# A mixture-of-experts stage on one core: the expert number read at another place in TensorE's queue, and the eight PSUM banks divided in another way

## The chip, the cores and the metric

The kernel runs on one core of a Trainium2 chip. The metric is the device time of one execution in microseconds; the time of a version is the median of its runs. A core has TensorE (PE, with its weight loads as PEld), VectorE (DVE), ScalarE (ACT), GpSimd (POOL) and SyncE (SP). Each works through its own instruction queue in order and meets the others only at semaphores.

## What is computed

An attention block over 4 x 512 tokens of width 128 comes first, and then a feed-forward block in which each token goes through a shared expert and through the two of eight experts that its router picks. Only the second block is touched by the change. Cut to what matters:

```python
def _L0_ffn_ref(x, ln_scale, ln_bias, gate_w, Wg, Wu, Wd, sWg, sWu, sWd):
    ...
    xf = x.reshape(-1, H)                       # 2048 x 128
    ...
    tk_probs, tk_idx = jax.lax.top_k(probs, TOP_K)
    ...
    out = _swiglu(xf, sWg, sWu, sWd)            # silu(x @ wg) * (x @ wu) @ wd
    for e in range(NUM_EXPERTS):
        out = out + w[:, e:e + 1] * _swiglu(xf, Wg[e], Wu[e], Wd[e])
    return out.reshape(B, S, H)
x = x + _layernorm(_L0_attn_ref(_layernorm(x, axis=-1), ...), axis=-1)
x = x + _layernorm(_L0_ffn_ref(_layernorm(x, axis=-1), ...), axis=-1)
return x
```

## The kernel before

The 2048 tokens are 16 tiles (`NT`) of 128 rows. Attention, router and layer norms run in slots; every engine has a function `body(k)` with its work of slot k, and the semaphores carry the order. As a token's two experts become known, GpSimd scatters its row into a DRAM buffer `xsD`, sorted by expert. That gives at most 39 blocks (`NB`) of 128 rows, each of one expert. Which expert a block has is known only on the chip: VectorE works it out (`block_map`) into the integers `e_int` (expert of a block) and `row_int` (first row of a block) and then raises `s_map_done`, once after each.

The expert stage is one loop of steps i = 0 to 56 in each engine. Step i starts item i: items 0 to 15 are the 16 tiles through the shared expert, item 16 + b is block b through its own expert. The last attention slots are spread over the first 8 steps (`tail_slots`). Operands are held as a high and a low part, so a product takes several matmuls. An item passes these points, each in its engine's queue:

- `gate_up(i)` on TensorE: three matmuls of 512 columns into a gate bank (lines 1515 to 1517). For a block, the weights are sliced out of `wx` by the expert number, which TensorE reads with `value_load` out of SBUF into a register (line 1509), behind a wait for the low part of the block's rows, `s_xbl`.
- `silu(i)` on ScalarE (line 1223), `hidden(i)` on VectorE (`hb`, line 931).
- `hidden_back(i)` on TensorE, one step later: two transposes of `hb` into a turn bank (line 1524). Then `hidden_high` on ScalarE (`hTh`, 1229) and `hidden_low` on VectorE (`hTl`, 935).
- `down(i)` on TensorE, two steps after the gate: four matmuls (line 1536). `results(i)` on VectorE adds the halves (line 944) and, for a block, GpSimd scatters the result to DRAM (line 700).

The rows of block b are fetched by SyncE (line 530) into one of six buffers `xg`. In step b + 14 TensorE transposes them (`rows_back`, line 1495), ScalarE makes the high part (`xbh`, 1235) and VectorE the low part (`xbl`, 949), and then the scatter's goals (985). The rows of blocks 0 and 1 are both done in step 15. `gate_up` of block b is in step b + 16.

So TensorE's queue holds in step i, in this order: gate of i, turning of i - 1, down of i - 2, rows of block i - 14. VectorE's holds `hb` of i, `hTl` of i - 1, result of i - 2, `xbl` of block i - 14, goal. Of the eight PSUM banks two are gate banks, two turn banks, two down banks, and two (`pv_ps`, `m_ps`) take transposed rows by turns.

Of the kernel before, what the change touches and what calls it, by code (L numbers as in the profile page):

```python
# [7 lines left out]
ALU = mybir.AluOpType  # L8
# [8 lines left out]
P = 128  # L17
# [49 lines left out]
def build(nc, x, ident, wq, wk, wv, bq, bk, bvt, wo, bo, w1, b1, w2, b2, relb, onehot,  # L67
# [8 lines left out]
    with ExitStack() as ctx:  # L76
# [645 lines left out]
        def _(ve):  # L722
# [203 lines left out]

            def hidden(i):
                ve.wait_ge(s_sl, i + 1)
                if i >= 2:
                    ve.wait_ge(s_ht, i - 1)  # L930
                ve.tensor_tensor(hb[:, i % 2], sl[:, i % 2], bank[i % 2][:, INTER:2 * INTER], ALU.mult).then_inc(s_hb, 1)  # L931

            def hidden_low(i):
                ve.wait_ge(s_hh, i + 1)
                ve.tensor_tensor(hTl[:, i % 2], bank[2 + i % 2][:, 0:INTER], hTh[:, i % 2].bitcast(F32), ALU.subtract).then_inc(s_hl, 1)  # L935

            def results(i):
                ve.wait_ge(s_y_mm, i + 1)
                y_ps = bank[4 + i % 2]
# [7 lines left out]
            def rows_low(b):  # L947
                ve.wait_ge(s_xbh, b + 1)
                ve.tensor_tensor(xbl[:, b % 3], (pv_ps, m_ps)[b % 2][:, 0:P], xbh[:, b % 3].bitcast(F32), ALU.subtract).then_inc(s_xbl, 1)
# [57 lines left out]
            for i in range(NT + NB + 2):  # L1007
# [7 lines left out]
                if i == NT - 1:  # L1015
                    rows_low(0)
                    rows_low(1)
                    goals(0)
                    goals(1)
                elif NT <= i < NT + NB - 2:  # L1020
# [45 lines left out]
        def _(ac):  # L1066
# [151 lines left out]

            def silu(i):
# [3 lines left out]
                ac.activation(sl[:, i % 2], bank[i % 2][:, 0:INTER], ACT.Silu).then_inc(s_sl, 1)  # L1223

            def hidden_high(i):
# [3 lines left out]
                ac.activation(hTh[:, i % 2], bank[2 + i % 2][:, 0:INTER], ACT.Copy).then_inc(s_hh, 1)  # L1229

            def rows_high(b):
# [3 lines left out]
                ac.activation(xbh[:, b % 3], (pv_ps, m_ps)[b % 2][:, 0:P], ACT.Copy).then_inc(s_xbh, 1)  # L1235
# [6 lines left out]
            for i in range(NT + NB + 1):  # L1242
# [5 lines left out]
                if i == NT - 1:  # L1248
                    rows_high(0)
                    rows_high(1)  # L1250
                elif NT <= i < NT + NB - 2:
# [14 lines left out]
        def _(pe):  # L1266
# [222 lines left out]
            def rows_back(b):  # L1489
                pe.wait_ge(xg_in[b % XG], 16 * (b // XG + 1))  # L1490
                if b >= 2:
                    pe.wait_ge(s_xbl, b - 1)
                elif b == 0:
                    pe.wait_ge(s_pv_ev, NT)
                pe.transpose((pv_ps, m_ps)[b % 2][:, 0:P], xg[:, b % XG, 0:D], ident_s[:]).then_inc(s_xt, 1)

            def gate_up(i):
# [4 lines left out]
                else:  # L1502
                    b = i - NT
                    pe.wait_ge(s_xbl, b + 1)
                    if b == 0:
                        pe.wait_ge(s_map_done, 2)
# [121 lines left out]
```

## Time and profile before

| | us |
|---|---|
| median of 3 runs (420.42 to 420.96) | 420.65 |
| the profiled execution, its own time | 421.2 |
| its span | 419.4 |
| of the span: attention, router and the first steps of the loop, up to the first block's gate | 313.6 |
| first gate of a block to last gate of a block (39 gates, 38 steps) | 67.1 |
| from there to the end (last results, scatter, fetch, layer norm, output) | 38.7 |

The profile is of one execution. A row of the timeline has start, length, engine, line and operation, with out<-in by the program's names; in brackets stands how long the engine was idle before and what released it. The rows of TensorE's queue proper (PEldq) are instructions that its sequencer executes itself: register work, and waits for semaphores. Only the row's length is executed work; the wait before it shows as a gap. A row's busy share alone does not say what bounds the stage.

### The profile page before, as it was taken

The numbers are of one execution on the slowest core, as the hardware profiler recorded it, in microseconds if no ns is written. First come the engines' busy times: TensorE is split into PE (matmuls) and PEld (weight loads), VectorE is DVE, ScalarE is ACT, GpSimd is POOL, SyncE is SP. The second block draws the span as 40 slices with busy tenths as digits, with TensorE's granted clock in tenths as the row PEclk, the third lists the DMA queues.
The fourth block names the chain that finished last, engine by engine and source line by source line (L and its number), as shares of the span: only waits on it lengthen the run. The fifth ranks groups of instructions, "written<-read, shape, count | busy, mean of one in ns | idle before, by whom it ended". The sixth has DMA issues, their size and how long they took to land.

```text
span 419.4 us, 7633 instructions
## 1 busy us (share of the span) xinstructions
PE 319.4 (76%) x1995; PEld 143.3 (34%) x1995; DVE 314.0 (75%) x769; ACT 246.6 (59%) x506; POOL 207.0 (49%) x337
## 2 busy tenths in 40 slices
PE   4498669888898889888888889658689999996000
PEld 1232111112222223222232223346467777774000
DVE  3779773688898999989999872345878777776591
ACT  2454333677787877777777879724345555554041
POOL 5263000012456476785767748885802555555153
PEclk9979787999999999999999999967999999999555
DMA  7579893448484744756638252653211222211702
GB/s 173 106 200 173 237 279 77 107 110 207 104 201 87 173 93 86 198 98 157 124 79 212 59 172 63 179 164 90 75 52 52 77 78 76 78 60 38 206 28 73
DMA packets 119897, 51.37 MB, mean 122 GB/s; under 512 B 81936, under 2 KB 112912, under 8 KB 119856
## 3 DMA queue, kind: packets, MB, share of 16 engines
q1 hardware_dynamic: 116048, 45.88, 46.2%
q0 software_dynamic: 2272, 4.67, 3.3%
q10 hardware_dynamic: 1536, 0.34, 0.4%
q8 instruction: 18, 0.29, 0.3%
q14 instruction: 23, 0.19, 0.1%
HBM read 23.97 MB, written 26.76 MB: 121 GB/s over the span
## 4 chain that ended last, share of the span: by engine, by line
PE 40%; DVE 27%; issue 12%; DMA 8%; ACT 6%; POOL 4%; SPq 2%; POOLq 0%; ACTq 0%; DVEq 0%
DVE nmx L888 13%; PE pv_ps L1476 9%; PE pair L1515 4%; PE pair L1425 4%; PE pair L1381 4%; PE pair L1536 3%; PE pair L1517 3%; PE pair L1516 3%; DVE arena L910 2%; PE m_ps L1308 2%; PE pair L1524 2%; DVE hb L931 2%; ACT sl L1223 2%; DMA attD<-arena 2%; DMA arena<-biasF 1%
## 5 line engine op out<-in xcount | busy, mean ns | idle before, releaser
L888 DVE TENSOR_REDUCE nmx<-pair 128x2 f32<-128x1024 f32 x128 | 154.7, 1217 | 30.7 <-PE pair L1381 30.1
L1213 ACT ACTIVATE arena<-pair 128x1024 f32<-128x1024 f32 x86 | 86.3, 1018 | 33.2 <-PE pair L1425 32.1
L1425 PE MATMUL pair<-stQ,stK 50*128 50x512 bf16 x256 | 50.8, 395 | 16.7 <-DVE nmx L888 14.4
L1381 PE MATMUL pair<-stK,stQ 48*128 48x512 bf16 x256 | 52.0, 403 | 10.3 <-DMA stK<-stack 7.2
L700 POOL DMA_INDIRECT accD<-yb,goal x39 | 37.3, 957 | 45.2 <-DVE goal L985 42.9
L1213 ACT ACTIVATE E_late<-pair 128x1024 f32<-128x1024 f32 x42 | 42.2, 1019 | 11.8 <-PE pair L1425 11.2
L1223 ACT ACTIVATE sl<-pair 128x256 f32<-128x256 f32 x55 | 21.1, 384 | 42.8 <-PE pair L1517 41.8
L1476 PE MATMUL pv_ps<-arena,vap 128*16 128x512 f32 x344 | 46.1, 608 | 0.0
L931 DVE TENSOR_TENSOR hb<-sl,pair 128x256 f32<-128x256 f32 x55 | 23.1, 420 | 30.1 <-ACT sl L1223 28.2
L1381 PEld LDWEIGHTS pair<-stK,stQ 48*128 48x128 bf16 x256 | 12.6, 94 | 75.3 <-DVE nmx L888 32.3
L612 POOL DMA_INDIRECT xsD<-arena,dest x32 | 35.2, 1100 | 6.1 <-issue 6.1
L1536 PE MATMUL pair<-wx,hTl 128*128 (+1 forms) x110 | 34.3, 333 | 0.3 <-DVE hTl L935 0.3
L1425 PEld LDWEIGHTS pair<-stQ,stK 50*128 50x128 bf16 x256 | 12.6, 94 | 52.9 <-DVE nmx L888 35.0
L1536 PE MATMUL pair<-wx,hTh 128*128 (+1 forms) x110 | 29.4, 289 | 0.0
L659 POOL TENSOR_TENSOR sig<-zr,phalf 128x1 f32<-128x1 f32 x16 | 9.1, 567 | 38.3 <-DVE zr L916 38.2
L1229 ACT ACTIVATE hTh<-pair 128x256 fp32r<-128x256 f32 x55 | 20.9, 380 | 7.9 <-PE pair L1524 7.7
L935 DVE TENSOR_TENSOR hTl<-pair,hTh 128x256 fp32r<-128x256 f32 x55 | 23.0, 419 | 3.3 <-ACT hTh L1229 3.3
L1524 PE MATMUL pair<-ident_s,hb 128*128 128x128 f32 x110 | 22.1, 283 | 1.9 <-DVE hb L931 1.8
L1515 PE MATMUL pair<-wx,xbl 128*128 x39 | 19.3, 494 | 5.1 <-DVE hb L931 2.1
L1476 PE MATMUL pv_ps<-E_late,vap 128*16 128x512 f32 x168 | 22.1, 597 | 0.0
L1536 PEld LDWEIGHTS pair<-wx,hTl 128*128 128x128 f32 x110 | 21.6, 197 | 1.1 <-issue 0.7
L1536 PEld LDWEIGHTS pair<-wx,hTh 128*128 128x128 f32 x110 | 21.7, 198 | 0.0
(211 smaller groups left out, 641.9 us busy)
## 6 DMA issues: line engine op xcount, KB each, us to landing
xsD<-zero SPq DMA_DIRECT2D x8, 1032.0 KB, 7.6
arena<-biasF SPq DMA_DIRECT2D x16, 262.0 KB, 5.4
attD<-arena SPq DMA_DIRECT2D x16, 256.0 KB
arena<-in_wexp SPq DMA_DIRECT2D x9, 384.0 KB, 4.1
stQ<-stack SPq DMA_DIRECT2D x32, 96.0 KB, 3.3
stK<-stack SPq DMA_DIRECT2D x32, 96.0 KB, 3.4
xg<-xsD SPq DMA_DIRECT2D x39, 64.5 KB
stack<-parts SPq DMA_DIRECT2D x6, 384.0 KB, 3.3
```

Source lines behind the costliest of these rows:

```text
L612: po.indirect_dma_start(xsD, bass.IndirectOffsetOnAxis(dest[:, u, 2 * (t % 2) + c:2 * (t % 2) + c + 1], 0), xrow[:, t % 6, c, :], None).th ...
L700: po.indirect_dma_start(accD, bass.IndirectOffsetOnAxis(goal[:, b:b + 1], 0), yb[:, b % YB], None).then_inc(y_out[b % YB], 16)
L888: ve.tensor_reduce(nmx[:, t % 2, jj, :, qt], pair[score_pair(k)][:], AX.X, ALU.max, negate=True).then_inc(s_s_max, 1)
L931: ve.tensor_tensor(hb[:, i % 2], sl[:, i % 2], bank[i % 2][:, INTER:2 * INTER], ALU.mult).then_inc(s_hb, 1)
L1213: ac.activation(E[n % 6], pair[scoreT_pair(k)][:], ACT.Exp).then_inc(s_e_done, 1)
L1223: ac.activation(sl[:, i % 2], bank[i % 2][:, 0:INTER], ACT.Silu).then_inc(s_sl, 1)
L1381: mm = pe.matmul(bank[2 * score_pair(k) + half], columns(stQ[t % 4], half, jj, STACK)[:, P * qt:P * qt + P], columns(stK[t % 4], half, jj, ...
L1425: mm = pe.matmul(bank[2 * scoreT_pair(k) + half], columns(stK[t % 4], half, jj, KROWS)[:, P * kt:P * kt + P], columns(stQ[t % 4], half, jj ...
L1476: mm = pe.matmul(pv_ps[32 * j:32 * j + 16, :], vap[:, t % 2, KT * j + kt, :], E[(8 * t + 2 * kt + j % 2) % 6][:, j // 2, :], start=(kt == ...
L1515: pe.matmul(bank[i % 2][:], low, w_high, start=True, stop=False)
L1524: tr = pe.transpose(bank[2 + i % 2][:, half * P:half * P + P], hb[:, i % 2, half * P:half * P + P], ident_s[:])
L1536: mm = pe.matmul(bank[4 + i % 2][:, 0:2 * D].rearrange("p (s c) -> p s c", s=2), part[:, i % 2, half * P:half * P + P], both, start=(half ...
```

## The change

- `value_load` moves. It stood in `gate_up` of its own block, behind the wait for `s_xbl`. It is now a function `expert_of(b)`, called in step b + 15 right behind that step's gate matmuls and ahead of its `hidden_back`, and it waits for nothing (for block 0, for `s_map_done`). `gate_up` of a block now waits for `s_xbl` itself.
- The eight banks: three gate banks (0 to 2), two turn banks (3, 4), two down banks (5 and `pv_ps`), and `m_ps` alone for the rows. A gate waits for `hb` of three items back instead of two. `rows_back(b)` waits for `xbl` of block b - 1 instead of b - 2. `down(1)` waits for the last use of `pv_ps` in attention.
- The rows of block 0 are turned in step 14 and those of block 1 in step 15, one a step from the start, on TensorE, ScalarE and VectorE alike.

```diff
             def rows_back(b):
                 pe.wait_ge(xg_in[b % XG], 16 * (b // XG + 1))
-                if b >= 2:
-                    pe.wait_ge(s_xbl, b - 1)
-                elif b == 0:
-                    pe.wait_ge(s_pv_ev, NT)
-                pe.transpose((pv_ps, m_ps)[b % 2][:, 0:P], xg[:, b % XG, 0:D], ident_s[:]).then_inc(s_xt, 1)
+                if b >= 1:
+                    pe.wait_ge(s_xbl, b)
+                else:
+                    pe.wait_ge(s_xfT_ev, NT)
+                    pe.wait_ge(s_map_done, 1)
+                pe.transpose(m_ps[:, 0:P], xg[:, b % XG, 0:D], ident_s[:]).then_inc(s_xt, 1)
+
+            def expert_of(b):
+                if b == 0:
+                    pe.wait_ge(s_map_done, 2)
+                first_of[b] = pe.value_load(e_int[b:b + 1, 0:1], min_val=0, max_val=NE)
...
                     pe.wait_ge(s_xbl, b + 1)
...
-                    e = pe.value_load(e_int[b:b + 1, 0:1], min_val=0, max_val=NE)
-                    first_of[b] = e
+                    e = first_of[b]
...
-                if i >= 2:
-                    pe.wait_ge(s_hb, i - 1)
-                pe.matmul(bank[i % 2][:], low, w_high, start=True, stop=False)
+                if i >= 3:
+                    pe.wait_ge(s_hb, i - 2)
+                pe.matmul(bank[i % 3][:], low, w_high, start=True, stop=False)
...
                 tail_slots(body, 2 * i)
+                if NT <= i + 1 < NT + NB:
+                    expert_of(i + 1 - NT)
                 if 1 <= i <= NT + NB:
                     hidden_back(i - 1)
                 if i >= 2:
                     down(i - 2)
-                if i == NT - 1:
-                    rows_back(0)
-                    rows_back(1)
-                elif NT <= i < NT + NB - 2:
+                if NT - 2 <= i < NT + NB - 2:
                     rows_back(i - NT + 2)
```

TensorE's queue in the middle of the blocks, before, from the rows of block 3 to the turning: the load (TENSOR_LOAD and the two register instructions behind it) waits for `xbl` and stands ahead of the gate.

```order
L1495 MATMUL m_ps<-ident_s,xg 128x128 [waits xbl,xg_in3]
L1509 TENSOR_LOAD e_int [waits xbl]
L1509 ISA x2
L1515 ISA [waits hb]
L1515 MATMUL pair0<-wx,xbl 128x512
L1516 ISA
L1516 MATMUL pair0<-wx,xbh 128x512
L1517 MATMUL pair0<-wx,xbh 128x512
L1524 MATMUL pair1<-ident_s,hb 128x128 [waits hl,hb]
```

The same place in the changed kernel, from the rows of block 4:

```order
L1492 MATMUL m_ps<-ident_s,xg 128x128 [waits xbl,xg_in4]
L1515 ISA [waits hb,xbl]
L1515 MATMUL pair0<-wx,xbl 128x512
L1516 ISA
L1516 MATMUL pair0<-wx,xbh 128x512
L1517 MATMUL pair0<-wx,xbh 128x512
L1497 TENSOR_LOAD e_int
L1497 ISA x2
L1524 MATMUL pair1<-ident_s,hb 128x128 [waits hl,hb]
```

The load has moved from ahead of a gate to behind the gate before, its wait has become a second wait of the gate, and it now stands ahead of the turning.

VectorE's queue at the start of the blocks, before, from `hb` of item 15 to `hTl` of item 15:

```order
L931 TENSOR_TENSOR hb<-sl,pair0 128x256 [waits ht,sl]
L935 TENSOR_TENSOR hTl<-pair1,hTh 128x256 [waits hh]
L944 TENSOR_REDUCE va<-pair2 128x128 [waits y_mm]
L949 TENSOR_TENSOR xbl<-pv_ps,xbh 128x128 [waits xbh]
L949 TENSOR_TENSOR xbl<-m_ps,xbh 128x128 [waits xbh]
L985 TENSOR_TENSOR goal<-xg,dump 128x1 [waits blank,xg_in0]
L985 TENSOR_TENSOR goal<-xg,dump 128x1 [waits blank,xg_in1]
L931 TENSOR_TENSOR hb<-sl,pair0 128x256 [waits ht,sl]
```

And now, from `hTl` of item 13:

```order
L937 TENSOR_TENSOR hTl<-pair2,hTh 128x256 [waits hh]
L946 TENSOR_REDUCE va<-pair2 128x128 [waits y_mm]
L951 TENSOR_TENSOR xbl<-m_ps,xbh 128x128 [waits xbh]
L987 TENSOR_TENSOR goal<-xg,dump 128x1 [waits blank,xg_in0]
L933 TENSOR_TENSOR hb<-sl,pair0 128x256 [waits ht,sl]
L937 TENSOR_TENSOR hTl<-pair1,hTh 128x256 [waits hh]
L946 TENSOR_REDUCE va<-pv_ps 128x128 [waits y_mm]
L951 TENSOR_TENSOR xbl<-m_ps,xbh 128x128 [waits xbh]
```

The first `xbl` has moved up by one step, ahead of `hb` of item 15, and the two no longer follow on each other.

## Rows read from the trace of the kernel before

**Rows 1.** Stretches: their us, busy time by engine (instructions), granted clock, DMA share.

```profile
313.60:380.70 67.10, 63.86 (x380) 51.96 (x380) 50.87 (x189) 35.37 (x113) 32.88 (x35) 1.00 0.23 69
```

**Rows 2.** Groups by line, 313.6 to 380.7: busy us, mean ns, idle before, releaser.

```profile
L1515 PEld LDWEIGHTS pair<-wx,xbl 128*128 128x128 f32 x39 | 7.3, 186 | 10.9 <-issue 9.5
```

**Rows 3.** Timeline of two steps: gates of blocks 10, 11, 12 and what follows.

```profile
331.06 0.19 PEld L1515 LDWEIGHTS pair<-wx,xbl 128*128 128x128 f32 x1 [0.30 <-issue]
...
331.63 0.37 PEld L1524 LDWEIGHTS pair<-ident_s,hb 128*128 128x128 f32 x2
331.65 0.28 DVE L949 TENSOR_TENSOR xbl<-m_ps,xbh 128x128 fp32r<-128x128 f32 x1
...
332.06 0.38 ACT L1223 ACTIVATE sl<-pair 128x256 f32<-128x256 f32 x1 [0.75 <-PE pair L1517]
...
332.34 0.38 ACT L1229 ACTIVATE hTh<-pair 128x256 fp32r<-128x256 f32 x1
...
332.47 0.42 DVE L931 TENSOR_TENSOR hb<-sl,pair 128x256 f32<-128x256 f32 x1 [0.48 <-ACT sl L1223]
...
332.71 0.19 PEld L1515 LDWEIGHTS pair<-wx,xbl 128*128 128x128 f32 x1
...
332.81 0.42 DVE L935 TENSOR_TENSOR hTl<-pair,hTh 128x256 fp32r<-128x256 f32 x1
...
333.15 0.41 DVE L944 TENSOR_REDUCE yb<-pair 128x128 f32<-128x256 f32 x1
...
333.48 0.28 DVE L949 TENSOR_TENSOR xbl<-pv_ps,xbh 128x128 fp32r<-128x128 f32 x1
...
334.56 0.19 PEld L1515 LDWEIGHTS pair<-wx,xbl 128*128 128x128 f32 x1 [0.31 <-issue]
```

**Rows 4.** TensorE's queue, line 1509, all blocks: ns min/median/max, first to last start.

```profile
L1509 PEldq TENSOR_LOAD <-e_int x39: 302/313/533, 312.6 to 379.9; - x39
```

**Rows 5.** The same queue, 316 to 319 in two answers, block 2's gate to block 3's.

```profile
L1515 PEldq FUSED_REGOPS  x1: 46/46/46, 317.0 to 317.0; - x1
...
L1522 PEldq EVENT_SEMAPHORE  x1: 51/51/51, 317.2 to 317.2; - x1
...
L1509 PEldq TENSOR_LOAD <-e_int x1: 302/302/302, 317.9 to 317.9; - x1
...
L1515 PEldq FUSED_REGOPS  x1: 46/46/46, 318.5 to 318.5; - x1
```

**Rows 6.** Timeline, steps 15 and 16: into the blocks, with SyncE's first fetches.

```profile
307.44 1.49 SPq L530 DMA_DIRECT2D xg<-xsD  x2
...
308.62 0.39 PE L1515 MATMUL pair<-wx,xlo 128*128 128x512 f32 x1
...
310.01 0.39 PE L1515 MATMUL pair<-wx,xlo 128*128 128x512 f32 x1
...
310.60 0.41 DVE L944 TENSOR_REDUCE va<-pair 128x128 f32<-128x256 f32 x1
...
311.40 0.27 PE L1495 MATMUL pv_ps<-ident_s,xg 128*128 128x128 f32 x1
...
312.32 0.28 DVE L949 TENSOR_TENSOR xbl<-pv_ps,xbh 128x128 fp32r<-128x128 f32 x1
...
313.60 0.49 PE L1515 MATMUL pair<-wx,xbl 128*128 x1 [1.82 <-DVE xbl L949]
```

**Rows 7.** Chain of work that ended last, in order of time: one transpose of rows.

```profile
315.25 0.11 PE pv_ps L1495
```

**Rows 8.** Timeline of TensorE: two gates that follow closely, blocks 22 and 23.

```profile
352.31 0.50 PE L1515 MATMUL pair<-wx,xbl 128*128 x1 [0.27 <-DVE hb L931]
...
353.84 0.49 PE L1515 MATMUL pair<-wx,xbl 128*128 x1
```

**Rows 9.** DMA engines, 307 to 309: busy tenths in 40 slices of 0.05 us.

```profile
DMA  0000000000000000000000000000627958675210
```

**Rows 10.** Timeline of GpSimd: a scatter that waits for nothing, the last one.

```profile
386.46 0.95 POOL L700 DMA_INDIRECT accD<-yb,goal  x1 [0.30 <-issue]
```

More of the change, by code:

```diff
@@ L925, in _ @@
                 body(k)
+            up_ps, turn_ps, y_banks = bank[0:3], bank[3:5], (bank[5], pv_ps)
             def hidden(i):
@@ L930, in hidden @@
                     ve.wait_ge(s_ht, i - 1)
-                ve.tensor_tensor(hb[:, i % 2], sl[:, i % 2], bank[i % 2][:, INTER:2 * INTER], ALU.mult).then_inc(s_hb, 1)
+                ve.tensor_tensor(hb[:, i % 2], sl[:, i % 2], up_ps[i % 3][:, INTER:2 * INTER], ALU.mult).then_inc(s_hb, 1)
             def hidden_low(i):
                 ve.wait_ge(s_hh, i + 1)
-                ve.tensor_tensor(hTl[:, i % 2], bank[2 + i % 2][:, 0:INTER], hTh[:, i % 2].bitcast(F32), ALU.subtract).then_inc(s_hl, 1)
+                ve.tensor_tensor(hTl[:, i % 2], turn_ps[i % 2][:, 0:INTER], hTh[:, i % 2].bitcast(F32), ALU.subtract).then_inc(s_hl, 1)
             def results(i):
                 ve.wait_ge(s_y_mm, i + 1)
-                y_ps = bank[4 + i % 2]
+                y_ps = y_banks[i % 2]
                 if i >= NT:
@@ L948, in rows_low @@
                 ve.wait_ge(s_xbh, b + 1)
-                ve.tensor_tensor(xbl[:, b % 3], (pv_ps, m_ps)[b % 2][:, 0:P], xbh[:, b % 3].bitcast(F32), ALU.subtract).then_inc(s_xbl, 1)
+                ve.tensor_tensor(xbl[:, b % 3], m_ps[:, 0:P], xbh[:, b % 3].bitcast(F32), ALU.subtract).then_inc(s_xbl, 1)
             def block_map():
@@ L1217, in _ @@
                 body(k)
+            up_ps, turn_ps = bank[0:3], bank[3:5]
             def silu(i):
@@ L1222, in silu @@
                     ac.wait_ge(s_hb, i - 1)
-                ac.activation(sl[:, i % 2], bank[i % 2][:, 0:INTER], ACT.Silu).then_inc(s_sl, 1)
+                ac.activation(sl[:, i % 2], up_ps[i % 3][:, 0:INTER], ACT.Silu).then_inc(s_sl, 1)
             def hidden_high(i):
@@ L1228, in hidden_high @@
                     ac.wait_ge(s_y_mm, i - 1)
-                ac.activation(hTh[:, i % 2], bank[2 + i % 2][:, 0:INTER], ACT.Copy).then_inc(s_hh, 1)
+                ac.activation(hTh[:, i % 2], turn_ps[i % 2][:, 0:INTER], ACT.Copy).then_inc(s_hh, 1)
             def rows_high(b):
@@ L1234, in rows_high @@
                     ac.wait_ge(s_gu, NT + b - 2)
-                ac.activation(xbh[:, b % 3], (pv_ps, m_ps)[b % 2][:, 0:P], ACT.Copy).then_inc(s_xbh, 1)
+                ac.activation(xbh[:, b % 3], m_ps[:, 0:P], ACT.Copy).then_inc(s_xbh, 1)
             def late_high(n):
@@ L1523, in hidden_back @@
                 for half in range(2):
-                    tr = pe.transpose(bank[2 + i % 2][:, half * P:half * P + P], hb[:, i % 2, half * P:half * P + P], ident_s[:])
+                    tr = pe.transpose(bank[3 + i % 2][:, half * P:half * P + P], hb[:, i % 2, half * P:half * P + P], ident_s[:])
                 tr.then_inc(s_ht, 1)
@@ L1535, in down @@
                     for part in (hTl, hTh):
-                        mm = pe.matmul(bank[4 + i % 2][:, 0:2 * D].rearrange("p (s c) -> p s c", s=2), part[:, i % 2, half * P:half * P + P], both,
+                        mm = pe.matmul((bank[5], pv_ps)[i % 2][:, 0:2 * D].rearrange("p (s c) -> p s c", s=2), part[:, i % 2, half * P:half * P + P], both,
                                        start=(half == 0 and part is hTl), stop=(half == 1 and part is hTh))
```

19 lines of the change are left out of this document (6 added, 13 removed).

## The prediction

> **What bounds the kernel now.** I first read the busy times by stretch. Between the first and the last gate of a block lie 67.1 us and 38 steps, 1.77 us a step [rows 1]. Added up over their records, TensorE is busy for 63.9 us of that, VectorE for 50.9, at a full granted clock (1.00, the 2.4 GHz level). TensorE looks full, but its records overlap, so that number is no proof. The groups by line say more: the first weight load of a block's gate stands behind 10.9 us of idle time in 39 cases, most of it put down to "issue", which means that no engine's work released it [rows 2]. Something in TensorE's own queue holds it up.
>
> The timeline of two steps shows what [rows 3]. `xbl` of block 12 ends at 333.48 + 0.28 = 333.76 and that block's gate loads its first weights at 334.56, 0.80 later. For block 11 it is 331.93 and 332.71, 0.78. The interval is the same in long and in short steps, so the gate hangs on `xbl` with a fixed price behind it, and the queue shows the price: a TENSOR_LOAD of 0.31 us, then register instructions, about 0.6 us from the load's start to the gate's first register instruction [rows 4, 5]. The load waits for `xbl` although it reads only the expert number, which has long been there.
>
> Now the loop closes over two steps: gate of block 10 at 331.06; `silu` at 332.06 (1.00 later, when the third matmul has ended); `hb` 332.47 (+0.41); `hTl` 332.81 (+0.34); result 333.15 (+0.34); `xbl` 333.48 (+0.33), ended at 333.76 (+0.28); gate of block 12 at 334.56 (+0.80). The sum is 3.50 us for two steps, 1.75 a step. **That loop, not an engine, is the bound**; over the whole stage the step is 1.77.
>
> **The change, part by part.** *The load leaves the loop.* What remains from gate to end of `xbl` is 3.50 - 0.80 = 2.70. Behind it now come the notice of the semaphore (under 0.05: the first load starts at 312.6, where the first `xbl` ends at 312.60, [rows 4, 6]), the transposes of the next block's rows, one more semaphore wait (0.05 as recorded, [rows 5]) and the gate's register instruction (0.05): I take 0.2 in all, so 2.90 for two steps, **1.45 a step**. The loop alone would thus let a step fall from 1.77 to 1.45. Something else is late before that.
>
> *TensorE's array.* One step of the shared items without a stall is 308.62 to 310.01, 1.39 [rows 6]. A block's step has one more transpose, which the chain of work counts at 0.11 [rows 7]. So 1.50.
>
> *TensorE's queue.* The sequencer runs the load whether it waits or not, and the load blocks what is queued behind it. The work of a whole step is seen where it waited for little: from the register instruction of block 2's gate at 317.0 to that of block 3's at 318.5, 1.5 us, with a load that starts at 317.9, just behind the end of its `xbl` [rows 5]. The closest two gates, blocks 22 and 23, stand 1.53 apart [rows 8]. All of a new step's instructions are in there, but for one: a gate has two waits where it had one, and the load none where it had one that rode on the load itself. That is one more separate wait instruction, 0.05 recorded and somewhat more with what surrounds it. With 0.06 for it on top of the 1.50 to 1.53 that were seen, a step takes **1.56 to 1.59**; I take 1.56, as the closest gates may hold a little waiting. Should the extra wait be hidden, 1.53 is left.
>
> The Trainium skill bears on this price: Perfetto Trace Analysis, "Sequencer-only Instruction", says that the profiler shows only the execute phase of such an instruction and not the wait or the pushing of the semaphore. By that 51 ns is a floor, and the step would be at the upper part of my interval. The sum stays as it is, since it is made from distances between rows.
>
> *What is queued behind the moved load.* It is the turning of item i - 1, for which ScalarE's `hTh` waits, then VectorE's `hTl`, and behind that, in VectorE's queue, the result and `xbl`. Today the turning's weights load 0.57 after the gate's (331.06 to 331.63, [rows 3]). With the load in between the sequencer reaches it some 0.3 (gate's instructions) + 0.6 (load) + 0.1 (wait) = 1.0 after the gate's register instruction. If the array starts the gate at once it idles for up to 0.4. But then the turning, the down product and the rows end at 1.0 + 0.1 + 0.8 = 1.9 after it, 0.35 later than the next gate's instruction at 1.56; so that gate starts late by 0.35, and its turning's idle time shrinks to 0.1. The array is thus kept fed by its queue, at no cost beyond the sequencer's 1.56. The late gate puts about 0.25 on the loop: (2.90 + 0.25) / 2 = 1.57. The two bounds nearly meet, a second reason for 1.56 rather than 1.50.
>
> *Three gate banks.* Gates never wait for `hb` of two items back: block 10's was free long before (its `hb` ended more than a step earlier). Worth nothing either way; the loop passes through `xbl`. *One bank for rows.* `rows_back(b + 1)` now waits for `xbl(b)`, but the gate of block b behind it waits for the same value; its cost is the transpose that I counted in the 0.2. *Down banks.* `down(1)` waits for the last use of `pv_ps`, which is over before the loop begins: nothing.
>
> *The start of the blocks.* Gate 15 to gate 16 takes 313.60 - 310.01 = 3.59 now, since both blocks' rows are turned at the end of step 15 (311.40) and the first `xbl` starts only at 312.32 [rows 6]. With block 0's rows at the end of step 14, gate 15 moves back by 0.11 to 310.12. Block 0's `xbl` follows the result at 310.60: 310.93 to 311.21. The gate of block 0 can then follow the step's other matmuls without a stall: 310.12 + 1.49 = 311.61, **2.0 us earlier**. This needs block 0's rows in SBUF by 309.9. SyncE issued the fetch at 307.44, and the DMA engines' first burst ends at 309.0 [rows 6, 9], 0.9 early. If the notice came later than that, TensorE would stall by the difference; as a bound, 1.5 us come out instead of 2.0.
>
> *GpSimd and the end.* A scatter that waits for nothing comes every 1.25 us (0.30 of idle time put down to nobody and 0.95 of work, [rows 10]), below 1.56, so GpSimd doesn't become the bound. Behind the last gate the chain is the old one. SyncE fetches six blocks ahead, over 9 us of lead against the 1.6 from issue to the end of the burst.
>
> **Sum.** 38 x 1.56 = 59.3 against 67.1: 7.8 less. With the 2.0 of the start 9.8. The profiled execution had 421.2, so 411.4. It lies 0.55 above the median of 420.65; from the median I forecast **410.9 us**.
>
> **Rivals.** (1) *The array is the bound:* the sequencer is ahead often enough that load and waits are hidden and a step takes 1.50. 38 x 1.50 = 57.0, 10.1 less, with the start 12.1: 408.5. For it: the 1.53 of [rows 8] holds load and all. Against it: the added wait, and a sequencer with no slack. The Trainium skill (TensorE: Matmul & The Clock Gate, "Architectural detail") gives TensorE's queue a depth of 64. By that rule some three steps fit in and the load is hidden whenever the sequencer gets ahead, which is this rival's time. The trace agrees that the queue holds several matmuls, as most of the load is hidden in short steps. But a queue doesn't fill when its sequencer is the slower one. Chance 0.2. (2) *The turned product is the bound:* the turning comes late behind the load, so `hTh`, `hTl`, result and `xbl` all come late, and the loop grows by more than my 0.25, say 0.4: 3.3 / 2 = 1.65. 38 x 1.65 = 62.7, 4.4 less, 6.4 with the start: 414.2. For it: `hTh` ends at 332.72 and `hTl` starts at 332.81, only 0.09 to spare [rows 3]. Chance 0.17. (3) *Slower:* the load is uncovered in every step and stands between gate and turning in full, so the array pays 1.50 + 0.6 = 2.1. 38 x 2.1 = 79.8, 12.7 more, less the 2.0: 431.4. It decides from the point at which more than 0.3 of the 0.6 is uncovered, (67.1 + 2.0) / 38 - 1.50. For it: the load blocks the queue at a worse place than before, since the matmuls ahead of it are three instead of seven. Against it: the late gate feeds the array, as worked out above. Chance 0.03. (4) *It doesn't do what it says:* the 0.80 behind `xbl` belongs to the wait and not to the load, and stays. Then only the start is gained, at most 2.0, 418.7, or with a stall for block 0's rows nothing. The starts of the load directly behind `xbl` speak against it. Chance 0.04, half of it within 0.2%.
>
> **How the numbers follow.** The forecast, steps of 1.53 to 1.60, has 0.56 and spans 409.7 to 412.4. Rival 1 has 0.2, rival 2 0.17, rivals 3 and 4 together 0.07. For 8 in 10 I take the forecast, nearly all of rival 1 and most of rival 2: 408.2 to 414.4. A measurement of this kernel can tell about 0.2% (0.8 us) from no change. Faster by more 0.94 (forecast, rivals 1 and 2, and what of 4 is a gain from the start alone), the same 0.03, slower 0.03.
>
> **What would show it.** Behind `xbl` the gate's weights load within 0.3 instead of 0.8. Gates of blocks stand about 1.56 apart, without the alternation of 1.66 and 1.84. The TENSOR_LOAD starts about 0.3 behind the gate's first register instruction. Gate 15 to the first block's gate takes about 1.5 instead of 3.6. The step is the sequencer's if its instructions follow without gaps and the array idles a little ahead of the turning; the array's if weights load as soon as the matmul before has started; the turned product's if TensorE's rows wait for `xbl`. I would be wrong if the load took longer at its new place, if block 0's rows landed after 309.9, or if the gap ahead of the turning weren't made good by the queue.

## The result and the profile after

| | before | after |
|---|---|---|
| median, us, 5 runs each on the same chip | 420.96 (420.42 to 421.75) | 416.73 (414.80 to 418.15) |
| ratio to before, 95% interval | | 0.9895 (0.9861 to 0.9929) |
| the profiled execution, its own time | 421.2 | 416.2 |
| its span | 419.4 | 414.4 |

The change makes the kernel 1.1% faster. The forecast was 410.9, with a range that ended at 414.4, so the direction was right and less than half of the gain came. Medians and ratios here and below are over the fast executions of a kernel alone, since some executions run over 1.5% longer at a lower granted clock.

The profiled execution loses 4.8 us against the forecast for it (416.2 against 411.4). The gates of the last shared tile and of the blocks divide that up. "Step" is the distance from the first to the last gate of a block, divided by 38.

| us | before | forecast | after |
|---|---|---|---|
| gate of item 0 | 265.99 | 265.99 | 267.84 |
| gate 15 | 310.01 | 310.12 | 311.38 |
| gate 15 to the first gate of a block | 3.59 | 1.49 | 1.81 |
| a step | 1.766 | 1.56 | 1.649 |
| last gate to the end of the span | 38.7 | 38.7 | 38.6 |

The steps miss by 38 x (1.649 - 1.56) = 3.4 us, gate 15 by 1.26 and the way from it to the first block's gate by 0.32, less 0.15 at the end: 4.8. The first term is what the experiments are about. The second is already there at the gate of item 0, 1.85 late, ahead of all that the change touches.

Steps and start together are 6.2 us of gain in the two profiles (38 x 0.117 and 1.78), or 1.5%, while the medians differ by 4.2 us. What makes the 2 us between them is open; how far timed ratios and profiles differ in the other runs stands under the reasons below.

The stretch from the first to the last gate of a block in the changed kernel, which answers to [rows 1], in the same columns:

```profile
313.20:375.84 62.64, 62.64 (x380) 48.34 (x380) 51.74 (x192) 36.52 (x114) 32.64 (x34) 1.00 0.27 76
```

It is 62.64 long instead of 67.10, with the granted clock full in both. The records of TensorE now fill the whole stretch, and one could take the array for the bound. The groups by line, which answer to [rows 2], say otherwise:

```profile
L1524 PEld LDWEIGHTS pair<-ident_s,hb 128*128 128x128 f32 x76 | 7.7, 141 | 10.9 <-issue 10.7
L1515 PEld LDWEIGHTS pair<-wx,xbl 128*128 128x128 f32 x39 | 7.4, 189 | 0.3 <-issue 0.3
```

The idle time ahead of the gate's first weights is gone, 0.3 us instead of 10.9. The same 10.9, again put down to "issue", now stands ahead of the turning (L1524), which is what is queued behind the load at its new place. That is 0.28 a step.

The timeline of one step of the changed kernel, blocks 11 and 12, to be held against [rows 3]:

```profile
331.33 0.48 PE L1515 MATMUL pair<-wx,xbl 128*128 x1
...
332.06 0.28 DVE L951 TENSOR_TENSOR xbl<-m_ps,xbh 128x128 fp32r<-128x128 f32 x1
332.10 0.20 PEld L1524 LDWEIGHTS pair<-ident_s,hb 128*128 128x128 f32 x2 [0.27 <-issue]
...
332.94 0.19 PEld L1515 LDWEIGHTS pair<-wx,xbl 128*128 128x128 f32 x1
332.96 0.48 PE L1515 MATMUL pair<-wx,xbl 128*128 x1
...
333.73 0.28 DVE L951 TENSOR_TENSOR xbl<-m_ps,xbh 128x128 fp32r<-128x128 f32 x1
```

`xbl` ends at 332.34, and the gate loads its weights 0.60 later, where the forecast had 0.2 to 0.3. TensorE does not wait for `xbl` here. The first instruction of its queue that needs it is the wait of the next rows (L1488), at 332.51, 0.17 behind the end of `xbl`; over 30 steps in the middle it is 0.09 to 0.23, in the median 0.13. Where such a wait does hang on `xbl`, as in runs below, it starts 0.04 behind it. So the loop over `xbl` has 0.09 to spare in the median and does not set the step. The queue of TensorE does. Its own instructions in the stretch 332.6 to 334.6, line by line (execution time in ns, then first and last start):

```profile
L1514 PEldq EVENT_SEMAPHORE  x2: 51/51/51, 332.6 to 334.3; - x2
L1515 PEldq FUSED_REGOPS  x2: 46/46/46, 332.7 to 334.4; - x2
L1516 PEldq FUSED_REGOPS  x2: 46/46/46, 332.9 to 334.5; - x2
L1497 PEldq TENSOR_LOAD <-e_int x1: 304/304/304, 333.0 to 333.0; - x1
L1497 PEldq FUSED_REGOPS  x1: 151/151/151, 333.4 to 333.4; - x1
L1497 PEldq SEQ_ASSERT  x1: 18/18/18, 333.6 to 333.6; - x1
L1522 PEldq EVENT_SEMAPHORE  x1: 51/51/51, 333.7 to 333.7; - x1
L1530 PEldq EVENT_SEMAPHORE  x1: 51/51/51, 333.8 to 333.8; - x1
L1538 PEldq FUSED_REGOPS  x2: 46/46/46, 333.9 to 334.0; - x2
L1488 PEldq EVENT_SEMAPHORE  x1: 51/51/51, 334.1 to 334.1; - x1
```

Read in the order of their starts they follow on each other without a hole. To a few hundredths the starts are: 332.71 (register instruction of the gate), 332.86, 332.99 (load), 333.36, 333.56, 333.65 (wait of the turning), 333.77 (wait of down), 333.86, 334.00, 334.12 (wait of the rows), 334.24 (first wait of the gate, L1514, the one that is new), 334.35. So a separate wait is recorded with 0.05 and takes **0.11 to 0.13** until the next instruction starts, about as long as a register instruction (0.12); the load with its two followers takes 0.66. A step of the queue is 1.62 to 1.63, and that is what most steps of the kernel are.

The rest of the 1.649 comes from five slower places. The gates of blocks 7, 8, 9 and 10 in the timeline:

```profile
324.64 0.48 PE L1515 MATMUL pair<-wx,xbl 128*128 x1
326.26 0.48 PE L1515 MATMUL pair<-wx,xbl 128*128 x1
327.99 0.48 PE L1515 MATMUL pair<-wx,xbl 128*128 x1
329.66 0.48 PE L1515 MATMUL pair<-wx,xbl 128*128 x1
```

After a step of 1.62 come one of 1.73 and two of 1.67. Such a step of 1.73 to 1.76 starts at 316.4, 326.3, 339.5, 354.3 and 367.6. The view of the DMA engines from 313 to 376 has one row with the same count:

```profile
q8 instruction: 5, 0.08, 0.6%
```

Its five packets move instructions, 16 KB each, and they come at 313.7, 327.0, 340.3, 355.3 and 368.4, the last four of them within such a slow step. In a second profile of the same kernel (below) three of the last four come one step later, so the two go together only roughly.

The start of the blocks, the timeline that answers to [rows 6]:

```profile
308.81 4.79 SPq L530 DMA_DIRECT2D xg<-xsD  x5
...
311.38 0.48 PE L1515 MATMUL pair<-wx,xlo 128*128 128x512 f32 x1
...
312.27 0.28 DVE L951 TENSOR_TENSOR xbl<-m_ps,xbh 128x128 fp32r<-128x128 f32 x1
...
313.19 0.19 PEld L1515 LDWEIGHTS pair<-wx,xbl 128*128 128x128 f32 x1 [0.29 <-issue]
```

Gate 15 to the first gate of a block is 1.81 instead of 3.59. The first `xbl` starts at 312.27, where the forecast's 310.93, moved by the 1.26 of gate 15, gives 312.19, so block 0's rows did not come late. It ends at 312.55, 0.64 ahead of that gate, and the idle time ahead of the gate is "issue" once more.

### The profile page after: what moved, and what is told of

Its sections match the earlier page's. It is cut to its first block, busy times and chain, and to the rows that moved or that the text cites. A ratio compares the mean times of both kernels' runs of the same rounds, so it can differ in the third digit from the quotient of the medians.

```text
span 414.4 us, 7672 instructions
## 1 busy us (share of the span) xinstructions
PE 324.9 (78%) x1995; PEld 142.7 (34%) x1995; DVE 314.9 (76%) x769; ACT 248.2 (60%) x506; POOL 206.9 (50%) x337
## 4 chain that ended last, share of the span: by engine, by line
PE 42%; DVE 26%; issue 11%; DMA 7%; POOL 5%; ACT 5%; SPq 2%; POOLq 0%; ACTq 0%; DVEq 0%
DVE nmx L888 13%; PE pv_ps L1472 9%; PE pair L1377 4%; PE pair L1421 4%; PE pair L1524 3%; PE pv_ps L1538 3%; PE pair L1538 3%; PE pair L1515 3%; PE pair L1517 3%; PE pair L1516 3%; DVE arena L910 3%; PE m_ps L1304 2%; DMA attD<-arena 2%; DMA arena<-biasF 1%; DVE arena L1044 1%
## 5 line engine op out<-in xcount | busy, mean ns | idle before, releaser
L1524 PE MATMUL pair<-ident_s,hb 128*128 128x128 f32 x110 | 23.7, 299 | 0.5 <-DVE hb L933 0.4
L1258 ACT ACTIVATE arena<-arena,nb,rs 128x128 f32<-128x128 f32 x16 | 6.7, 482 | 20.5 <-POOL nb L707 20.5
L648 POOL TENSOR_TENSOR arena<-arena 128x128 f32<-128x128 f32 x16 | 7.3, 459 | 22.1 <-DVE arena L910 22.1
L1538 PE MATMUL pair<-wx,hTl 128*128 (+1 forms) x56 | 17.9, 340 | 0.3 <-DVE hTl L937 0.3
L1524 PEld LDWEIGHTS pair<-ident_s,hb 128*128 128x128 f32 x110 | 13.0, 152 | 14.7 <-issue 11.4
```

What stands on the lines that cost most here:

```text
L1524: tr = pe.transpose(bank[3 + i % 2][:, half * P:half * P + P], hb[:, i % 2, half * P:half * P + P], ident_s[:])
L1538: mm = pe.matmul((bank[5], pv_ps)[i % 2][:, 0:2 * D].rearrange("p (s c) -> p s c", s=2), part[:, i % 2, half * P:half * P + P], both, star ...
```

## The experiments

The theory is that the sequencer of TensorE bounds the changed kernel's step, by its load and its separate waits. The rivals are the loop over `xbl`, the array, and an effect of the new banks. Ratios are to the kernel before, on the same chip, with their 95% interval. The kernel before had 421.5 us beside the runs with the load alone, the banks alone, the second load and two waits out, 425.3 beside the run with one load and the three with the load behind down, and 423.3 beside the rest, so between these groups only ratios can be compared. Where a run's row of gates stands (PE MATMUL, x39), the two times in it are the first and the last gate of a block, and their distance divided by 38 is the step. "At the start" is the distance from gate 15 to the first gate of a block (after: 1.81).

### Which part of the change does it

**The load alone.** The banks, their waits and the start of the rows stay as before; the load moves.

```diff
+            def expert_of(b):
+                if b == 0:
+                    pe.wait_ge(s_map_done, 2)
+                first_of[b] = pe.value_load(e_int[b:b + 1, 0:1], min_val=0, max_val=NE)
...
                 tail_slots(body, 2 * i)
+                if NT <= i + 1 < NT + NB:
+                    expert_of(i + 1 - NT)
```

> The kernel before with the load moved and nothing else: banks and waits by twos, rows of blocks 0 and 1 both in step 15. Theory A (TensorE's sequencer is the bound of the changed kernel; it needs 1.62 us for a step, 1.65 with its slower steps): a step of 1.62 to 1.65 here too, 38 steps = 62.7 instead of 67.1, so 4.4 us less; from gate 15 to gate 16 some 3.0 instead of 3.59, as the 0.8 behind xbl shrinks to 0.2; in all 5 us less, near 416. Rival B (the banks make the gain possible, since the loop goes through them): a step stays above 1.70 and less than 2 us are gained.

```profile
L1518 PE MATMUL pair<-wx,xbl x39: 389/478/497, 314.4 to 377.0; 128*128 x39
```

415.50 us, ratio 0.9864 (0.9828 to 0.9901), a step of 1.647 and 2.74 at the start. All of the gain in the steps is the load's.

**The banks alone.** Banks, waits and early rows as in the changed kernel; the load stays in `gate_up` behind its wait.

```diff
-                pe.matmul(bank[i % 2][:], low, w_high, start=True, stop=False)
+                pe.matmul(bank[i % 3][:], low, w_high, start=True, stop=False)
...
-                pe.transpose((pv_ps, m_ps)[b % 2][:, 0:P], xg[:, b % XG, 0:D], ident_s[:]).then_inc(s_xt, 1)
+                pe.transpose(m_ps[:, 0:P], xg[:, b % XG, 0:D], ident_s[:]).then_inc(s_xt, 1)
```

> The changed kernel with the load back at its old place, behind the wait for xbl: the new banks and the early start alone. Theory A: the loop over xbl and load is whole again, a step of 1.75 to 1.77; the start, with block 0's rows in step 14, still gains up to 1.8; in all 0 to 2 us less than before, 419 to 421. Rival B: a step falls to 1.70 or less.

```profile
L1512 PE MATMUL pair<-wx,xbl x39: 478/497/499, 311.7 to 380.8; 128*128 x39
```

422.59 us, ratio 1.0029 (1.0004 to 1.0054). A step is 1.819, which is 0.053 more than before, or 2.0 us over the stage, so the expected 1.75 to 1.77 was missed; the start takes 2.52 instead of 3.59, 1.1 us less. The sum, +0.9 us or 0.2%, is about what was timed. With one bank for rows the wait of the next rows for `xbl` stands ahead of the load: in the middle of the stage that wait starts 0.04 behind the end of `xbl` in nearly every step and the load 0.13 after it, where in the kernel before the load itself starts 0.04 behind. That is 0.13 in a loop of two steps, 0.06 a step.

### Is it the sequencer

**A second load in each step,** of the same number, its result unused.

```diff
                 first_of[b] = pe.value_load(e_int[b:b + 1, 0:1], min_val=0, max_val=NE)
+                pe.value_load(e_int[b:b + 1, 0:1], min_val=0, max_val=NE)
```

> The changed kernel with a second load of the same number behind the first, into a register nobody uses. Theory A: the load with its two register instructions takes 0.66 from its start to the next instruction's, all of it on the bound: a step of 2.28, 38 x 0.66 = 25 us more than the changed kernel, near 442. If the queue hides loads (the array is the bound) less than 10 us more.

```profile
331.64 0.19 PEld L1516 LDWEIGHTS pair<-wx,xbl 128*128 128x128 f32 x1
...
333.16 0.20 PEld L1525 LDWEIGHTS pair<-ident_s,hb 128*128 128x128 f32 x2 [0.98 <-issue]
...
333.99 0.19 PEld L1516 LDWEIGHTS pair<-wx,xbl 128*128 128x128 f32 x1
```

440.14 us, ratio 1.0448 (1.0405 to 1.0490), a step of 2.329: 0.68 more, the load's 0.66 in full. The idle time ahead of the turning grows from 0.27 to 0.98. Had any part of the extra load been hidden, it would have added less.

**One load for all blocks.** Only block 0's number is read and every block uses that expert, so all but the blocks of that expert are computed with a wrong one. The matmuls are as many as before. TensorE's own queue loses more than the load: the four register instructions a step that go with gate and down are gone as well, and of 11 instructions 4 are left.

```diff
-                first_of[b] = pe.value_load(e_int[b:b + 1, 0:1], min_val=0, max_val=NE)
+                if b == 0:
+                    pe.wait_ge(s_map_done, 2)
+                    first_of[b] = pe.value_load(e_int[b:b + 1, 0:1], min_val=0, max_val=NE)
+                else:
+                    first_of[b] = first_of[0]
```

> The changed kernel with the expert number read once, for block 0, and this number used for all blocks (so 38 of the 39 blocks are computed with a wrong expert). The matmuls keep their register slices. Theory A (the sequencer is the bound of the changed kernel, with 0.66 of its 1.62 in the load): that work falls to 0.96, and the next bound shows, TensorE's array at 1.50 to 1.53 a step; 38 x 0.12 = 4.6 us less than the changed kernel, near 412. If the banks or VectorE bound it, a step stays at 1.60 or more.

```profile
L1517 PE MATMUL pair<-wx,xbl x39: 388/482/493, 314.9 to 372.1; 128*128 x39
L1540 PEldq FUSED_REGOPS  x2: 46/46/46, 318.6 to 318.8; - x2
```

412.58 us, ratio 0.9747 (0.9679 to 0.9816), a step of 1.506. Of the down product's register instructions (L1540), two a step before, two in all are left. The step is the array's 1.50, and far above what is left in the queue: with the sequencer's work gone the array is the bound. As more than the load went, this run does not price the load; the run before does. The slow steps are gone as well, but for one of 1.61, as the sequencer now has slack.

**Two waits out of the gate.** The gate's waits for `hb` and for `xbl` are implied: the turning of two steps ago waited for the same `hb`, and the rows of the next block, queued ahead of the gate, for the same `xbl`.

```diff
-                    pe.wait_ge(s_xbl, b + 1)
+                    if b == NB - 1:
+                        pe.wait_ge(s_xbl, b + 1)
...
-                if i >= 3:
-                    pe.wait_ge(s_hb, i - 2)
```

> The changed kernel without the two waits of gate_up that an earlier instruction of the same queue has made already (hb of three items back, which hidden_back waited for in the step before, and xbl of the own block, which rows_back waited for just ahead; for the last block it stays). Nothing of the computation changes. Theory A: one separate wait instruction less a step, 0.12 from its start to the next instruction's, so a step of 1.50 to 1.53 instead of 1.62 to 1.65; 38 x 0.12 = 4.5 us less than the changed kernel, near 412. Rival C (an engine, TensorE's array or VectorE, is as late as the sequencer): less than 1.5 us.

```profile
332.90 0.28 DVE L951 TENSOR_TENSOR xbl<-m_ps,xbh 128x128 fp32r<-128x128 f32 x1
333.02 0.39 ACT L1222 ACTIVATE sl<-pair 128x256 f32<-128x256 f32 x1 [0.42 <-PE pair L1516]
...
333.66 0.19 PEld L1514 LDWEIGHTS pair<-wx,xbl 128*128 128x128 f32 x1
333.68 0.48 PE L1514 MATMUL pair<-wx,xbl 128*128 x1
...
334.39 0.22 PEld L1523 LDWEIGHTS pair<-ident_s,hb 128*128 128x128 f32 x2 [0.21 <-issue]
...
334.67 0.39 ACT L1222 ACTIVATE sl<-pair 128x256 f32<-128x256 f32 x1 [0.43 <-PE pair L1516]
```

412.53 us, ratio 0.9787 (0.9756 to 0.9818), against 0.9895 of the changed kernel. The time is the expected 412, but by luck: a step is 1.604 and not 0.12 below 1.649, so that the steps give 1.7 us of the 4.5. Of the two waits one was an instruction of its own, and the queue has 10 a step instead of 11. The next bound lies close by: the loop over `xbl` with the late gate. `xbl` ends at 333.18; the wait of the next rows starts 0.04 behind it, and the gate's register instruction at 333.36. From there `silu` of that gate is 1.31 away (334.67), then `hb` 0.42, `hTl` 0.34, result 0.34, `xbl` 0.33 and its 0.28, and 0.16 back to a gate: 3.18 us for two steps, 1.59. The rows' wait starts 0.04 behind `xbl` in 18 of 30 steps in the middle, and in none of the changed kernel; in the others `xbl` was there earlier and the queue, with its slow places, still sets the step. So the two bounds take turns here, and this run alone does not single out the loop; the run with four waits out does. From the array's own start of the gate `silu` is only 1.00 away [rows 3]; the 0.3 are the array's lag behind its queue, which the forecast had at 0.25.

### Can the load stand elsewhere

**The load behind down** instead of between gate and turning.

```diff
-                if NT <= i + 1 < NT + NB:
-                    expert_of(i + 1 - NT)
                 if 1 <= i <= NT + NB:
                     hidden_back(i - 1)
                 if i >= 2:
                     down(i - 2)
+                if NT <= i + 1 < NT + NB:
+                    expert_of(i + 1 - NT)
```

> The changed kernel with the load one place later: behind the down product and ahead of the rows' transpose, instead of between gate and turning. The same instructions and waits. Theory A (the sum of the sequencer's work bounds a step, wherever the load stands): 1.62 to 1.65 as in the changed kernel, no difference beyond 1 us. Theory D (the load's place matters: between gate and turning it makes the array late by 0.25, and the loop over xbl with that lag, 1.60, is what bounds): a step of 1.55 or less, 3 us and more less.

```profile
333.83 0.42 DVE L937 TENSOR_TENSOR hTl<-pair,hTh 128x256 fp32r<-128x256 f32 x1
...
335.54 0.19 PEld L1515 LDWEIGHTS pair<-wx,xbl 128*128 128x128 f32 x1
```

The load in the same stretch, from the queue's view:

```profile
L1497 PEldq TENSOR_LOAD <-e_int x1: 312/312/312, 334.6 to 334.6; - x1
```

420.71 us, ratio 0.9909 (0.9878 to 0.9941), a step of 1.737. By its step it is worse than the changed kernel, which neither theory expected; the timed ratios (0.9909 and 0.9895) do not tell the two apart. The steps take 1.62 and 1.83 by turns. In the long one down waits for `hTl`, which ends at 334.25, and the load stands behind that wait: it starts at 334.55, and the next gate loads weights at 335.54. The load is again in series with a late result, with `hTl` now instead of `xbl`.

**The same place with four waits fewer** (the two of the gate, the turn bank's for `hTl`, the down bank's for the result), and **the same with the banks of before** (there the gate keeps its wait for `xbl`, and the rows lose theirs).

> The load behind the down product and, besides the two waits of the gate, two more waits left out that are covered by others: hidden_back's for hTl of two items back (down waited for it in the step before) and down's for the result of two items back (VectorE does it ahead of the hTl that down waits for). That is three separate wait instructions less a step. The sequencer's work falls to 1.62 - 0.36 = 1.26, the array has work queued while the load runs, the loop over xbl has no lag (1.45): TensorE's array bounds, 1.50 to 1.53 a step with the hiccups; against the version without spare waits in the gate (1.604) 38 x 0.09 = 3.4 us less, near 409. If VectorE or the xbl loop bounds, 1.58 or more.

> The same load place and the same waits left out, on the banks of the kernel before (two gate, two turn, two down, two for rows) and with the rows of blocks 0 and 1 both in step 15. Theory A (the banks carry nothing): a step of 1.50 to 1.53 as on the new banks; the start of the blocks takes 2.7 as with the load moved alone, 1.2 more than on the new banks; near 410. If the third gate bank carries part of the gain, a step of 1.57 or more.

They give 418.44 us, ratio 0.9870 (0.9818 to 0.9923), with a step of 1.678, and 417.97 us, ratio 0.9850 (0.9803 to 0.9898), with 1.626 and 2.79 at the start. Both expectations missed, for the same reason: shortening the queue does little as long as the load stands behind a wait that ends late. Ahead of down's first register instruction, which now waits for `hTl`, the queue stands for about 0.4 a step in both. The banks of before give the shorter step here, by 0.052, which no run explains.

**The load at its place, the four waits out.**

```diff
-                    pe.wait_ge(s_xbl, b + 1)
+                    if b == NB - 1:
+                        pe.wait_ge(s_xbl, b + 1)
...
-                if i >= 3:
-                    pe.wait_ge(s_hb, i - 2)
...
-                if i >= 2:
-                    pe.wait_ge(s_hl, i - 1)
...
-                if i >= 2:
-                    pe.wait_ge(s_y_done, i - 1)
```

> The changed kernel with the load at its new place (between the gate and the turning), and with four waits out of TensorE's queue that another wait or the order of the queue already implies: the gate's wait for hb and for xbl, the turn bank's wait for hTl, the down bank's wait for the result. Theory A (TensorE's sequencer bounds the step, and a separate wait costs it about 0.12 us from its start to the next instruction): with four waits fewer it needs 1.62 - 4 x 0.12 = 1.14 of its own, so it is no longer the bound. What stays is the loop over xbl, 3.20/2 = 1.60 as read in the run that took waits out of the changed kernel, less one wait between xbl and the gate (0.06 a step): 1.54. Its first gate 1.5 us behind gate 15. Ratio to the kernel before 0.973 to 0.977. Rival B (only the load itself counts, the waits ride along with other instructions): 1.60 to 1.65 a step, ratio 0.978 to 0.985. A step under 1.50 would speak against both, since the array needs 1.50.

```profile
L1514 PE MATMUL pair<-wx,xbl x39: 389/479/497, 311.8 to 370.4; 128*128 x39
```

413.07 us, a step of 1.544 and 1.55 at the start, as the sequencer theory, with the shorter loop behind it, had them. The queue has 8 instructions a step, and the rows' wait starts 0.04 behind the end of `xbl` in all of 30 steps in the middle: the loop over `xbl` is now the bound. The timed ratio, 0.9819 (0.9741 to 0.9896), which rests on three executions, lies above the expected 0.973 to 0.977, though its interval holds them; the profiled execution, 410.7 against 421.2, has 0.975.

### A version that beats both

**`xbl` ahead of the result** in VectorE's queue, with the four waits out.

```diff
+                if NT - 2 <= i < NT + NB - 2:
+                    rows_low(i - NT + 2)
                 if i >= 2:
                     results(i - 2)
                 if NT - 2 <= i < NT + NB - 2:
-                    rows_low(i - NT + 2)
                     goals(i - NT + 2)
```

> As the run before, and VectorE makes xbl of a step ahead of the result of that step instead of behind it. If the loop over xbl is the bound once the sequencer is not, this takes the result's 0.34 out of the loop: (3.08 - 0.34)/2 = 1.37, below the array, so the step is the array's 1.50 to 1.53, and the ratio 0.970 to 0.973. If the loop is not the bound, the step stays where the run before has it, and the ratio too (0.973 to 0.977). If the later result holds up the scatter or the down bank, the step grows above 1.6.

```profile
331.13 0.37 PEld L1522 LDWEIGHTS pair<-ident_s,hb 128*128 128x128 f32 x2
331.17 0.29 DVE L951 TENSOR_TENSOR xbl<-m_ps,xbh 128x128 fp32r<-128x128 f32 x1
...
332.06 0.19 PEld L1515 LDWEIGHTS pair<-wx,xbl 128*128 128x128 f32 x1
332.09 0.48 PE L1515 MATMUL pair<-wx,xbl 128*128 x1
```

410.33 us, ratio 0.9696 (0.9632 to 0.9761), a step of 1.504 and 1.50 at the start. In the step shown the turning's weights load without idle time, and `xbl` ends 0.6 ahead of its gate. The array is the bound, and both loop and queue have slack: 1.504 is also what is left when most of the queue's work is gone (1.506, the run with one load).

**The same with the banks and the start of before.**

> The banks and the rows of the kernel before (two gate, two turn, two down, two for rows; rows of blocks 0 and 1 both in step 15), with the load between gate and turning, the same four waits out and xbl ahead of the result. If the new banks carry nothing but the start, the step is that of the run with the new banks (1.50 to 1.53) and the first block's gate comes 2.7 us behind gate 15 instead of 1.6: about 1.1 us slower, ratio 0.972 to 0.976. If three gate banks or the single rows bank matter once the waits are gone, the step differs by 0.03 or more.

```profile
L1515 PE MATMUL pair<-wx,xbl x39: 388/481/493, 316.3 to 373.6; 128*128 x39
```

413.44 us, ratio 0.9778 (0.9723 to 0.9832), a little above the expected 0.972 to 0.976; a step of 1.507 and 2.75 at the start. The steps are the same to 0.003. The banks buy nothing in the step, and the early first rows 2.75 - 1.50 = 1.25 us. Whether block 0's rows could be taken early on the old banks was not tried. The timed ratios lie further apart than 1.25 us (0.3%), but their intervals overlap.

**The changed kernel once more.**

> The changed kernel once more, nothing altered. It tells what of the missing 4.8 us belongs to the change and what to the execution. Theory: step 1.65 and 1.8 us from gate 15 to the first block's gate again, since both are set by TensorE's instructions; from the first gate of the loop to gate 15 (44.0 before, 43.5 after) and the time of the loop's first gate (266.0 before, 267.8 after) move by up to 2 us either way without any cause in the change. Ratio 0.986 to 0.991. Rival: the changed kernel really loses 1 to 2 us in the attention part, so its first gate comes at 267 or later again and the ratio is 0.989 or more.

```profile
L1515 PE MATMUL pair<-wx,xbl x39: 393/478/497, 312.2 to 375.0; 128*128 x39
```

418.06 us, ratio 0.9899 (0.9831 to 0.9967). The step comes again with 1.651, and the start takes 1.66. The gate of item 0 stands at 265.98, where it stood before the change (265.99), and not at 267.84; gate 15 stands at 310.55, 0.43 behind the forecast instead of 1.26. The stretch from 200 to 265, ahead of all that the change touches, in this execution:

```profile
200.00:265.00 65.00, 56.45 (x401) 17.57 (x399) 49.56 (x100) 53.08 (x95) 45.56 (x80) 1.00 0.49 114
```

and in the first profile of the changed kernel:

```profile
200.00:265.00 65.00, 56.80 (x383) 17.55 (x376) 48.22 (x94) 51.04 (x91) 43.30 (x76) 0.95 0.44 107
```

With a granted clock of 1.00 it does 401 matmuls, with 0.95 only 383. The program is the same, so the 1.85 us belong to that execution and not to the change.

## Why the forecast was wrong

**The bound before: right.** The load in series with `xbl` was the 0.80, and moving it alone gives the whole gain of the steps. Rival 4 is out.

**TensorE's queue: the step that failed.** The forecast had rightly made the sequencer the next bound, but mis-sized the term: 1.50 + 0.06 = 1.56, and 1.649 came. Three things make up the 0.089. The extra wait adds 0.11 and not 0.06. The trace of before already had that price: within the interval of [rows 5] waits start at 317.25 and 317.37 and the next instruction at 317.48. The interval, read as closely, is 1.52 (316.98 to 318.50) and not 1.50, which makes 1.62 for the steady step. And the forecast had no term for the slow steps, which add 0.03 to the mean. Over 38 steps that is 3.4 us. The 51 ns recorded for a wait is indeed only the execute phase, as the Trainium skill has it (Perfetto Trace Analysis, "Sequencer-only Instruction"); the trace agrees, 0.05 of the 0.12. The forecast named that and then left its price near the floor.

**The loop over `xbl`: right, but below the bound.** 1.57 was worked out. With two waits out it sets part of the steps (1.60 in the mean); with four out it sets all of them, at 1.54, and with `xbl` ahead of the result it is no bound any more. Rival 2, 1.65 a step and 414.2 us, comes nearest to the measured step, for another reason: the array does idle 0.27 ahead of the turning, but TensorE's rows never wait for `xbl`, which has 0.09 to spare in the median.

**TensorE's array: right.** 1.50 was worked out and 1.504 to 1.507 measured in the three runs in which it was the bound. Rival 1 failed, as the sequencer never got ahead: the second load, with its full 0.68, shows that nothing of it was hidden. The queue's depth of 64 (TensorE: Matmul & The Clock Gate, "Architectural detail", in the Trainium skill) does not bring this gain while the sequencer is the slower one.

**Three gate banks, down banks: nothing, as said, as far as the runs change all banks together. One bank for rows:** 0.053 a step while the load hung on `xbl`, which the forecast's nothing would have missed; in the changed kernel nothing that can be told from 1.647 with two.

**The start: nearly right.** 1.78 came of the 2.0, and 1.93 in the repeated run. The rows of block 0 were in time. The rest is put down to the queue, as the idle time ahead of the first gate is "issue"; with four waits out the start takes 1.55.

**Rival 3 (slower): out.** The array was kept fed by its queue but for 0.28 a step ahead of the turning, where the forecast had the idle time shrink to 0.1 and this rival had 0.6.

**What else was missing.** Of the profiled execution's miss 1.26 us stand at gate 15, against 0.43 in the repeated run of the same kernel. The difference belongs to the execution, whose attention stage ran at a lower granted clock. The forecast's range gave the execution no room of its own. The median missed by 5.8 us, of which steps and start explain 3.7; the rest stays open. Both timed ratios of the changed kernel (0.9895 and 0.9899) are 0.4 to 0.5% above the 0.985 that steps and start add up to. Over the other runs the same comparison lies between 0.3% below and 0.7% above, so that timed differences under some 0.5% say little here, and the step is the safer measure.

## What to carry to other kernels

A register load or a wait is work of the queue's sequencer: price each at the distance between two starts in a gap-free piece of the queue, in the trace that is at hand before the change, not at the length that is recorded, and add up the whole queue before moving anything. A load belongs ahead of every wait that ends late, not merely ahead of the one it stood behind. When the sequencer is the bound, waits that another wait implies are the cheapest thing to take out, and after each one the next loop has to be read anew.

## What was not expected of the hardware

- A separate semaphore wait on TensorE's queue takes 0.11 to 0.13 us to the next start though 0.05 is recorded, and a register load with its two followers 0.66 (0.30 + 0.15 + 0.02 recorded).
- Every 10 to 15 us a gap-free queue loses 0.11 us in one step and 0.05 in each of the next two, near a transfer of 16 KB of instructions. All of it falls on one place of the step: in the changed kernel from the gate's second register instruction to the load, 0.13 to 0.26, while all other distances are constant to 0.02. The kernel before has such a place too, 0.15 to 0.28, behind the gate's register instruction. The Trainium skill (Runtime: NRT & Kernel Launch, "Instruction fetch mechanics") has instructions fetched in blocks of 16 KiB, 256 instructions, at a cost that is mostly hidden. The rows of a step are 31 (10 matmuls, 10 weight loads, 11 of the queue), so that such a block lasts about 8.3 steps, an estimate from that page's figure; the distances between the slow steps here are 6 to 9 steps. In the three runs in which the array is the bound no step after the fifth takes over 1.52. That the transfer causes the slow step was not tested on its own.
- The granted clock in the attention stage differs from one execution of the changed kernel to the next, 1.00 or 0.95 from 200 to 265 us. In the fourteen profiles, whose programs agree up to there, the gate of item 0 came between 265.1 and 270.6 us.
